# Graph attention with a mixture of experts: the adjacency conversion and the mean of the setup placed elsewhere

### Which function is being tuned?

```python
def _L0_gnn_ref(x, adj, W_w, W_b, a):        # x is layer-normalised, [4096, 256]
    h = (x @ W_w.T + W_b).reshape(Bn, H, D)                      # H = 8, D = 32
    a_src, a_dst = (a[:D, 0], a[D:, 0])
    s_src = jnp.einsum('bhd,d->bh', h, a_src)
    s_dst = jnp.einsum('bhd,d->bh', h, a_dst)
    e = jax.nn.leaky_relu(s_src[:, None, :] + s_dst[None, :, :], negative_slope=0.2)
    e = jnp.where(adj[:, :, None] == 0, jnp.float32(-1000000000.0), e)
    attn = jax.nn.softmax(e, axis=1)
    h_prime = jnp.einsum('ijh,jhd->ihd', attn, h).reshape(Bn, H * D)
    return jax.nn.elu(h_prime)
...
x = x + _L0_gnn_ref(_layernorm(x, axis=-1), adj, ...)
x = x + _L0_ffn_ref(_layernorm(x, axis=-1)[None], ...)[0]
```

### What does the change do?

- Staging: nine buffers instead of two. Two are the old ones, two lie in the mask ring, two in the value buffer, three in parts of the transposed input that projected tiles no longer need.
- Conversion of the 16 first pairs: ten by ScalarE (function Sign), seven of them in the setup and three in head 0; six by VectorE in head 0. The first two pairs of the second block are converted in head 1 instead of head 0.
- The 32 mean products leave the projection: eight in head 0, four in each of heads 1 to 6. The copy of the mean moves to head 7.
- The weights are prepared ahead of the first statistics, and the projection no longer waits for the identity matrix at its start. Six accumulators are in use instead of five.
- Head 0's value columns are made in two halves; those of later heads one head later, written straight to the buffer that TensorE reads, and still stored for the later blocks.
- The small constant loads go after pair 11.

```diff
+PAIR_BUF = [0, 1, 2, 3, 4, 5, 6, 7, 8, 0, 1, 6, 7, 8, 0, 1]
+ACT_PAIRS = [0, 1, 2, 3, 4, 5, 6, 7, 9, 11]
+ACT_EARLY = {3: [0], 4: [1], 5: [2], 6: [3, 4], 7: [5]}
+ACT_LATER = {1: [7], 2: [9], 3: [11]}
+DVE_PAIRS = [n for n in range(NPAIR) if n not in ACT_PAIRS]
+MEAN_OF = [range(0, 8)] + [range(4 * h + 4, 4 * h + 8) for h in range(1, 7)] + [range(0)]
...
-    h_ps_buf = [acc[q][k] for q in range(2) for k in range(3)][0:5]
-    hm_acc = acc[1][2]
+    h_ps_buf = [acc[0][2], acc[1][0], acc[1][1], acc[1][2], acc[0][0], acc[0][1]]
+    hm_acc = aux[1]
...
+        def first_pair(n):
+            k = PAIR_BUF[n]
+            if k >= 6:
+                sp.wait_ge(S["h_ps"], 8 * (k - 6) + 8)
+            if PAIR_USE[n]:
+                pair_made(sp, max(i for i in range(n) if PAIR_BUF[i] == k))
+            load_pair(0, n, k)
...
-            last = nc.tensor.matmul(hm_acc[:, 0:D], ones[:, :], hp[:, t, :], start=(t == 0), stop=(t == NT - 1))
+
+        def add_to_mean(t):
+
+            last = nc.tensor.matmul(hm_acc[:, 0:D], ones[:, :], hp[:, t, :], start=(t == 0), stop=(t == NT - 1), skip_group_check=True)
...
             for n in range(NG):
+                if g < H and n < len(MEAN_OF[g]):
+                    add_to_mean(MEAN_OF[g][n])
...
+        def convert_first(n):
+            k = PAIR_BUF[n]
+            act.wait_ge(adj_in[k], PAIR_USE[n] * 16 + 16)
+            act.wait_ge(S["stats_ok"], 2 * n + 2)
+            nc.scalar.activation(mask[0][:, 2 * n:2 * n + 2, :], stage[k].bitcast(U32), ACT.Sign, scale=-1.0, saturate=False).then_inc(S["aconv"], 1)
...
+            for n in ACT_EARLY.get(k, []):
+                convert_first(n)
...
-                if b == 0 and h + 2 < H and n == (5 if h else 7):
-                    v_high(h + 2)
+                if 0 < g < H - 1 and n == 5:
+                    v_high(g + 1)
+                if g == 0:
+                    for m in ACT_LATER.get(n, []):
+                        convert_first(m)
...
-            if t >= CONV_T and t % 2 and t < CONV_T + 2 * CONV_N:
-                n = (t - CONV_T) // 2
-                convert(0, n, n % 2, n // 2 * 16 + 16)
...
+                if first and n == 0:
+                    v_first(0)
+                    v_first(1)
+                if first:
+                    for m in DVE_PAIRS:
+                        if m // 2 == n + 2 or n == 0 and m < 4:
+                            convert(0, m, PAIR_BUF[m], PAIR_USE[m] * 16 + 16)
...
+                if g == 1 and n < 2:
+                    convert(1, n, n, PAIR_BUF.count(n) * 16 + 16)
```

More of the change, by code:

```diff
@@ L61 @@
 LG = 4
+PAIR_BUF = [0, 1, 2, 3, 4, 5, 6, 7, 8, 0, 1, 6, 7, 8, 0, 1]
+PAIR_USE = [PAIR_BUF[:n].count(k) for n, k in enumerate(PAIR_BUF)]
+ACT_PAIRS = [0, 1, 2, 3, 4, 5, 6, 7, 9, 11]
[3 more added lines that the diff above has]
+MEAN_OF = [range(0, 8)] + [range(4 * h + 4, 4 * h + 8) for h in range(1, 7)] + [range(0)]
 LATE_OF = {6: [0], 7: [1, 2, 3], 8: [4], 11: [5, 6, 7], 12: [8, 9, 10], 13: [11, 12, 13], 14: [14, 15, 16], 15: [17, 18, 19]}
@@ L150, in layer @@
         fw = sb("fw", [P, 2, NT, H])
-        lnc = sb("lnc", [P, 1])
+        lnc = sb("lnc", [P, 2])
     with ExitStack() as second:
@@ L171, in layer, with stage_at @@
     x_sb = region(6 * EW * 2, NT * D, F32).rearrange("p (t d) -> p t d", d=D)
-    stage = region(home(E) * 2, STAGE * 2 * BI, I32).rearrange("p (k a i) -> p k a i", k=STAGE, a=2)
+    def stage_at(byte):
+        return region(byte, 2 * BI, I32).rearrange("p (a i) -> p a i", a=2)
+    stage = [stage_at(home(E) * 2 + k * 8 * BI) for k in range(STAGE)]
+    stage += [stage_at(3 * EW * 2 + NT * BI + k * 8 * BI) for k in range(2)]
+    stage += [stage_at(WBUF + k * 8 * BI) for k in range(2)]
     rows16 = region(6 * EW * 2, NT * RW, F16).rearrange("p (t c) -> p t c", c=RW)
@@ L189, in layer @@
     xt_sb = flat[:, 0:NT * BI].bitcast(F32).rearrange("p (c n) -> p c n", c=DC)
+    stage += [xt_sb[:, :, k * BI:(k + 1) * BI].bitcast(I32) for k in range(3)]
     hp = hext[:, :, S0:CW]
@@ L229, in layer @@
     ee = rr
-    names = """w_in a_in ident_ok stats_ok var_ok std_ok h_ps h_ok sT_ps sT_ok wa_ps wa_ok dmx_ok dmxa_ok fw_in
-        fw_ok be_ok dcur_ok v32_ok vhi_ok vb_ok v_st v_out d_ok d_out hm_ps hm_ok dch pch conv_ok dve_t act_t m_ready pe_done
+    names = """wn_in wx_in wb_in aconv v0_ok vhi0 a_in ident_ok stats_ok var_ok std_ok h_ps h_ok sT_ps sT_ok wa_ps wa_ok dmx_ok dmxa_ok fw_in
+        fw_ok be_ok dcur_ok v32_ok vhi_ok vb_ok v_st d_ok d_out hm_ps hm_ok dch pch conv_ok dve_t act_t m_ready pe_done
         comb_ok bm_ok hp_ok z_ok z_out whi_ok wlo_ok rr_ok ee_ok x2_ok st2_ok hm_in hp3_ok ach
@@ L243, in layer @@
     v_in = [sem(f"v_in{q}") for q in range(2)]
+    d_in = [sem(f"d_in{q}") for q in range(2)]
+    v_out = [sem(f"v_out{q}") for q in range(2)]
     st_out = [sem(f"st_out{k}") for k in range(2)]
     sc_in = [sem(f"sc_in{q}") for q in range(2)]
-    adj_in = [sem(f"adj_in{k}") for k in range(STAGE)]
+    adj_in = [sem(f"adj_in{k}") for k in range(len(stage))]
     late_in = [sem(f"late_in{k}") for k in range(4)]
@@ L255, in v_dst, with pair_made @@
     def v_dst(h):
-        v = v_cur[:, h, :, :] if h < 2 else v16
-        return v.rearrange("p t (s l c) -> p t s l c", s=2, l=2)
+        return v_cur[:, h % 2, :, :].rearrange("p t (s l c) -> p t s l c", s=2, l=2)
+    def pair_made(eng, n):
+        if n in ACT_PAIRS:
+            eng.wait_ge(S["aconv"], ACT_PAIRS.index(n) + 1)
+        else:
+            eng.wait_ge(S["conv_ok"], DVE_PAIRS.index(n) + 1)
     def units_of(g):
@@ L290, in _, with load_pair @@
     def _(sp):
-        sp.dma_start(wn_sb[:, :, :], w_n.rearrange("(c p) n -> p c n", p=P)).then_inc(S["w_in"], 16)
-        sp.dma_start(wext[:, :, S0:CW], w_t.rearrange("(c p) n -> p c n", p=P)).then_inc(S["w_in"], 16)
+        sp.dma_start(wn_sb[:, :, :], w_n.rearrange("(c p) n -> p c n", p=P)).then_inc(S["wn_in"], 16)
+        sp.dma_start(wext[:, :, S0:CW], w_t.rearrange("(c p) n -> p c n", p=P)).then_inc(S["wx_in"], 16)
+        def load_pair(b, n, k):
+            sp.dma_start(stage[k], adj_v[bass.ds(b, 1), n].rearrange("a p k i -> (a p) k i")).then_inc(adj_in[k], 16)
+        def first_pair(n):
[5 more added lines that the diff above has]
+            load_pair(0, n, k)
         for k in range(4):
@@ L295, in _ @@
             sp.dma_start(x_sb[:, k * 8:k * 8 + 8, :], x[k * 1024:(k + 1) * 1024, :].rearrange("(t p) d -> p t d", p=P)).then_inc(x_in[k], 16)
[L297 to L305, removed]
-            if n == 12:
[L307 to L312, removed]
+            if k:
+                first_pair(k - 1)
+        for n in range(3, 7):
+            first_pair(n)
+        for k in range(2):
+            sp.wait_ge(st_out[k], 16)
+        for q in range(2):
+            sp.dma_start(s_cur[:, q, :], s_dram[q:q + 1, 0:BI].broadcast_to([P, BI])).then_inc(sc_in[q], 16)
+        for n in range(7, NPAIR):
+            if n == 12:
+                sp.dma_start(wgf, w_route.rearrange("(c p) e -> p c e", p=P)).then_inc(S["wg_in"], 16)
+                sp.dma_start(bg_sb, b_route.rearrange("(a e) -> a e", a=1).broadcast_to([P, E])).then_inc(S["cst_in"], 16)
+                sp.dma_start(b1_sb[:, :], b1_all.rearrange("(g p) -> p g", p=P)).then_inc(S["b1_in"], 16)
+            first_pair(n)
+        for k in range(2):
+            sp.wait_ge(st_out[k], 16 * (NT // 8))
         sp.wait_ge(S["d_ok"], 1)
@@ L343, in _ @@
                     for k in range(2):
-                        sp.wait_ge(S["conv_ok"], g * 2 + NPAIR - 1 + k)
+                        if g:
+                            sp.wait_ge(S["conv_ok"], g * 2 + len(DVE_PAIRS) - 1 + k)
+                        else:
+                            pair_made(sp, NPAIR - 2 + k)
                         load_pair(b + 1, 2 * h + k, k)
@@ L351, in _ @@
                     sp.wait_ge(S["v_st"], 32)
-                if b == 0 and h + 2 < H:
-                    sp.wait_ge(S["vb_ok"], h + 3)
-                    sp.dma_start(v_dram[h + 2], v16.rearrange("p t c -> p (t c)")).then_inc(S["v_out"], 16)
+                if 0 < g < H - 1:
+                    sp.wait_ge(S["vb_ok"], g + 2)
+                    sp.dma_start(v_dram[g + 1], v_cur[:, 1 - q, :, :].rearrange("p t c -> p (t c)")).then_inc(v_out[1 - q], 16)
                 if g == H - 1:
@@ L363, in _ @@
                 if g == 3 * H:
-                    sp.wait_ge(S["conv_ok"], NB * NPAIR)
+                    sp.wait_ge(S["conv_ok"], len(DVE_PAIRS) + (NB - 1) * NPAIR)
                     for k in range(WB):
@@ L371, in _ @@
                     b2, h2 = (g + 2) // H, (g + 2) % H
-                    if b == 0 and h + 2 < H:
-                        sp.wait_ge(S["v_out"], 16 * (h + 1))
                     sp.wait_ge(S["pe_done"], g * NG + NG)
-                    sp.dma_start(v_cur[:, q, :, :].rearrange("p t c -> p (t c)"), v_dram[h2]).then_inc(v_in[q], 16)
```

(157 more changed lines are left out.)

1 line of the change is left out of this document (removed).

### What does the profiler show before the change?

How to read it: one execution, slowest core, us unless ns; L and a number is a source line. 1 busy time by engine, 2 the same in 40 slices (tenths; PEclk the granted TensorE clock), 3 DMA queues, 4 the chain that set the end, 5 groups by cost and what they waited for, 6 DMA issues and landing times.

```text
span 1502.6 us, 54952 instructions
## 1 busy us (share of the span) xinstructions
PE 1409.4 (94%) x22674; PEld 1321.6 (88%) x22675; DVE 1186.1 (79%) x2084; ACT 1094.0 (73%) x1424; POOL 196.3 (13%) x160
## 2 busy tenths in 40 slices
PE   6848999999999999999999999989999999999997
PEld 4648999999999899999999998879899898989996
DVE  4789999999999999999999967566655565655554
ACT  0079999999999999999999976759543343434332
POOL 0000000000000000000000005443032222323232
PEclk9969999999999999999999999999999999999999
DMA  9774646466565646554121214367432232323220
GB/s 296 273 252 178 224 166 229 146 223 207 195 245 178 237 165 237 195 186 174 54 97 47 82 43 157 127 187 259 136 52 42 40 50 41 54 42 52 43 47 7
DMA packets 94773, 212.78 MB, mean 142 GB/s; under 512 B 24001, under 2 KB 57282, under 8 KB 89602
## 3 DMA queue, kind: packets, MB, share of 16 engines
q1 hardware_dynamic: 79744, 193.11, 37.2%
q0 software_dynamic: 14304, 16.87, 6.5%
q10 hardware_dynamic: 546, 0.13, 0.1%
HBM read 169.21 MB, written 42.68 MB: 141 GB/s over the span
## 4 chain that ended last, share of the span: by engine, by line
PE 44%; ACT 40%; DVE 9%; issue 5%; DMA 2%; POOL 0%; POOLq 0%; DVEq 0%; SPq 0%; ACTq 0%
ACT w_sb L773 36%; PE acc L600 18%; PE acc L585 17%; PE acc L616 4%; PE acc L618 2%; DMA w_sb<-adj_t 2%; PE aux L574 1%; DVE w_sb L983 1%; DVE w_sb L1219 1%; ACT w_sb L702 1%; DVE w_sb L868 1%; PE acc L519 1%; DVE stats L836 1%; ACT w_sb L696 1%; DVE hh L1288 1%
## 5 line engine op out<-in xcount | busy, mean ns | idle before, releaser
L616 PE MATMUL acc<-w_sb 128*128 128x132 f16 x8192 | 736.6, 223 | 51.8 <-DVE w_sb L1219 33.7
L616 PEld LDWEIGHTS acc<-w_sb 128*128 128x128 fp8e4 x8192 | 722.0, 98 | 62.5 <-DVE w_sb L1219 41.9
L773 ACT ACTIVATE w_sb<-w_sb,d_cur 128x1024 fp8e4<-128x1024 f32 x704 | 738.0, 1159 | 1.3 <-PE acc L618 1.3
L618 PE MATMUL acc<-w_sb 128*128 128x66 f16 x8192 | 733.3, 193 | 3.3 <-issue 2.7
L618 PEld LDWEIGHTS acc<-w_sb 128*128 128x128 fp8e4 x8192 | 721.5, 98 | 4.9 <-issue 4.8
L725 ACT ACTIVATE hf<-acc,b_sb 128x256 f32<-128x256 f32 x440 | 186.6, 480 | 302.7 <-PE acc L585 299.0
L1219 DVE TENSOR_TENSOR w_sb<-w_sb 128x1024 uint32<-128x1024 uint32 x256 | 312.9, 1222 | 14.5 <-ACT w_sb L773 13.5
L600 PE MATMUL acc<-w_sb,hh 128*128 (+1 forms) x2640 | 298.3, 273 | 6.5 <-DVE hh L1288 6.4
L585 PE MATMUL acc<-xt,w_sb 128*128 128x256 f16 x2640 | 297.2, 273 | 0.0
L600 PEld LDWEIGHTS acc<-w_sb,hh 128*128 128x128 f16 x2640 | 255.4, 98 | 36.9 <-DVE hh L1288 7.2
L585 PEld LDWEIGHTS acc<-xt,w_sb 128*128 (+1 forms) x2640 | 258.2, 98 | 29.8
(11 more groups left out here) (181 smaller groups left out, 657.3 us busy)
## 6 DMA issues: line engine op xcount, KB each, us to landing
w_sb<-adj_t SPq DMA_DIRECT2D x64, 1024.0 KB, 9.7
w_sb<-v_dram SPq DMA_DIRECT2D x30, 1056.0 KB, 4.8
w_sb<-s_dram SPq DMA_DIRECT2D x32, 512.0 KB, 6.1
hext<-w_all SPq DMA_DIRECT2D x20, 512.0 KB, 5.1
xs<-xs_dram SPq DMA_DIRECT2D x39, 258.0 KB, 2.7
v_dram<-w_sb SPq DMA_DIRECT2D x8, 1056.0 KB, 4.0
w_sb<-w_all SPq DMA_DIRECT2D x16, 512.0 KB, 4.3
w_dram<-w_sb SPq DMA_DIRECT2D x16, 512.0 KB, 2.9
```

What stands on the lines that cost most here:

```text
L616: nc.tensor.matmul(acc_tile(q, it, 0, VW), m_ring[:, slot, it * P:(it + 1) * P], v_cur[:, q, j, :], start=(j == 0 and it % 3 == 0), stop=F ...
L618: last = nc.tensor.matmul(acc_tile(q, it, 2 * VC, VW), mask[b % 2][:, j, it * P:(it + 1) * P], v_cur[:, q, j, 2 * VC:VW], start=False, sto ...
L773: nc.scalar.activation(m_ring[:, j % (RING * GJ), :], s_cur[:, q, :], ACT.Relu, bias=d_cur[:, q, 1, j:j + 1], scale=STEP, saturate=False). ...
```

### How long did it take before?

| | before |
|---|---|
| device time, median of 3 (lowest to highest) | 1506.19 us (1505.86 to 1507.2) |
| the profiled execution | 1504.98 us, span 1502.6 us |
| PE, DVE, ACT busy, share of the span | 94%, 79%, 73% |
| projection: first matmul to last mean product | 19.9 to 74.9 us |
| value columns of head 0 begin | 78.6 us |
| TensorE busy 80 to 90, 90 to 100, 100 to 110 us | 0.00, 8.49, 5.59 us |
| granted clock 80 to 90, 90 to 100, 100 to 110, 110 to 120 us | 0.50, 0.71, 0.66, 1.00 |
| weighted matmuls done by 200 us | 2036 of 16384 |

### Did it help?

New time over old: 0.9917, so faster.

The changed kernel takes 1493.06 us, median of four runs (1492.59 to 1495.87), where the kernel before took 1506.03 us beside it (1505.41 to 1507.2). The ratio is 0.9917 with a 95% interval of 0.99 to 0.9934: 13 us faster, where 22 us were forecast.

A forecast was written before the change was run, and what follows sets the result against it. No engine is full in the first 125 us; mean products, conversions and two-buffer staging hold the projection, ScalarE paces early heads. -18 - 4 - 6 + 3 + 2 + 1.5, about -22 us, gives 1484 us, between 1471 and 1498.

The forecast's parts named there:

- Projection shortened by 18 us, begun 4 us sooner: Projection: 32 tiles need about 36 us instead of 54.6; reordered weight preparation and no identity wait start it 4 us sooner.
- The grounds for it: Projection: tiles held by mean products (18.8 us of TensorE), ten VectorE conversions (12.2 us) and staging with two buffers.
- Head 0 shortened by 6 us: Head 0: chain loses the 8.01 us wait for a pair; ScalarE gets three conversions, one head's value columns leave; 6 us saved.
- Mean products in heads 0 to 6, 3 us of coupling: Early heads: four mean products bring TensorE to about 23 us a head beside ScalarE's 25; coupling loses 3 us in all.
- Value copy in head 6, 2 us: Head 6: one value copy on ScalarE moves there from head 0 and adds 2 us.
- Two more conversions in head 1, 1.5 us: Head 1: two more conversions add 1 to 2 us, entered in the sum as 1.5.
- the way to a slower kernel: Seven heads: engines wait for each other 4 us or more each, late pairs hold head 0; near 1515 us; slower: 0.04.

### Why was the prediction right about the setup and promised 9 us too much?

**The main cause.** The kernel became 13 us faster (ratio 0.9917, interval 0.99 to 0.9934) because head 0 starts 21.0 us earlier: its first weighted matmul moved from 90.07 to 69.05 us. Head 0 itself gave back 3.5 us of this, head 1 3.1 us and head 6 2.8 us. Of the 21.0 us, 5.0 us come from the earlier first eviction (22.24 to 17.20 us) and 16.1 us from a shorter projection (51.6 us from the first to the last eviction, now 35.5 us); the way from the last eviction to the first weighted matmul stayed 16 us. The projection was held by two things in turn: TensorE's mean products, and VectorE's waits for pairs of the adjacency in two staging buffers. Moving only the mean products out of the old kernel's projection brought the first weighted matmul 0.3 us forward and no measurable time (ratio 0.999, 0.9978 to 1.0002), since VectorE, in order, still stood for pairs: its waits for TensorE fell by 2.2 us and those for pairs rose from 6.5 to 7.7 us. Putting the mean products back into the changed kernel's projection, with five accumulators as before, cost 8.5 us at the first weighted matmul and gave 1499.53 us; the other 12.5 us of the 21.0 us stayed. How these 12.5 us split between the nine buffers and the rest of the change no run separates, but for the 5.0 us of the earlier start.

**Projection shortened by 18 us, begun 4 us sooner: right.** Measured 16.1 and 5.0 us, 21.0 us at the first weighted matmul against 22 forecast; the two small misses partly cancel. A tile does cost about 1.0 us of TensorE, as forecast. The 54.6 us taken for the old projection should read 55.0 us.

**The grounds for it were only half right.** The forecast named mean products, conversions on VectorE and shallow staging as one sum. The move of the conversions was not needed for the time: with six of ScalarE's ten pairs given back to VectorE in the projection, and nine buffers kept, the first weighted matmul came at 69.88 us and the time was 1491.44 us. VectorE then paid 4.0 us in the projection, and ScalarE saved 3.2 us between the last eviction and head 0, as it no longer had conversions ahead of the exponentials. What counted, as far as the waits show, was that a pair had landed when its conversion came up: with nine buffers the six conversions stood 0.0 us for transfers, with two buffers ten stood 6.5 us. The Trainium skill, in Perfetto Trace Analysis, section Optimization Strategy, says that the same gap repeating on an engine "can mean there isn't enough SBUF/PSUM for the next tile to be allocated". The trace before agrees: VectorE stood 0.9 to 1.5 us ahead of five of the ten conversions. Here the gap stood on VectorE, through which every tile has to pass as well.

**Head 0 shortened by 6 us: wrong, and this is the step that failed.** From its first weighted matmul to its eviction head 0 took 37.8 us before and 41.3 us after: 3.5 us longer, a miss of 9.5 us. The other misses nearly cancel, so this one is as large as the whole error of 9 us. The forecast took the 8.01 us that a pair's transfer has on the chain for time that head 0 would lose. The transfer did leave the chain, but VectorE had worked during most of it and stood only 2.54 us for the pair. VectorE and ScalarE of the kernel before (start us, us, line, names, forms, count, and in brackets the idle time):

```profile
101.87 1.23 DVE L868 TENSOR_SCALAR w_sb<-w_sb 128x2048 uint8<-128x2048 int32 x1 [2.54 <-DMA w_sb<-adj_t]
```

```profile
97.57 2.05 ACT L696 ACTIVATE w_sb<-w_sb 128x2112 f16<-128x2112 f32 x1 [6.00 <-DVE w_sb L900]
```

In both kernels VectorE comes to the eviction of head 0 straight from its own work, without a wait, so its time accounts for head 0. Before, it was busy 34.9 us and idle 2.9 us in this stretch; after, busy 32.2 us and idle 9.0 us. So the work fell by only 2.7 us: one head's value columns left, about 4.8 us, but one more conversion and part of head 0's own columns came in. Even without any idle time head 0 would have become only 5.5 us shorter. Instead the idle time rose by 6.2 us, because ScalarE and VectorE now wait for each other in turn. ScalarE stood 5.07 us for the value columns of head 1, placed in group 2 of VectorE's program, and VectorE then stood 6.83 us for ScalarE's comparisons of group 3, while TensorE was busy 1.49 us in 80 to 90 us. With these columns alone made in group 1 the kernel took 1486.53 us, ratio 0.9873 (0.9856 to 0.9889): ScalarE's stop fell to 0.29 us, VectorE's idle time in head 0 to 4.3 us, and head 0 and the last head came 4.4 us sooner, though head 0 began 0.4 us later. So 4.8 of the 9.5 us of the miss were this order of two programs, which a run shows. The other 4.7 us are read from the accounts and not shown by a run: VectorE's work fell by 2.8 us there and not by 6, and its idle time was still 1.5 us above the old one. ScalarE's three conversions, which the forecast took to be paid by the value copy that left, are 5.4 to 5.7 us of work between comparisons; how much of the idle time they cause stays open. The old trace already showed ScalarE standing 6.00 us for head 1's columns, as in the row above, and the forecast never followed the two programs against each other.

**Mean products in heads 0 to 6, 3 us of coupling: too high.** Heads 2 to 5 went from 24.89 to 25.02 us each, 0.5 us in all. TensorE just had room for them under ScalarE's 25 us a head: its busy time in 160 to 280 us rose from 112.1 to 118.2 us.

**Value copy in head 6, 2 us: a little too low.** Head 6 went from 22.19 to 25.01 us, 2.8 us; its four mean products lie in this as well.

**Two more conversions in head 1, 1.5 us: mechanism half seen.** Head 1 went from 25.44 to 28.50 us, 3.1 us. Three conversions of 1.22 us stand between the two evictions instead of two; the rest is a wait of VectorE for a pair of the next block, 2.26 us against 0.46 us before. In the chain SyncE asks for that pair only when a store of value columns of 13.55 us has landed.

**The range held the time** (1471 to 1498 us), and the way to a slower kernel, engines coupled by 4 us in each of seven heads, did not come: heads 2 to 5 were coupled by 0.1 us each.

### What carries over to other kernels?

When a stage shows several causes of delay on one in-order engine, don't add up what each would save: here one part alone was worth 0.3 us, and the same part 8.5 us once the staging was deep enough. Before a transfer's time on the chain is booked as saved, read how long the engine really stood for it, here 2.54 us of 8.01 us. Then lay the programs of the two engines side by side and see which of them stands next, for the work of one may be placed behind the other's. When transfers are late, more buffers can matter more than a free engine: ask whether the next load could even have been asked for.

### What was not expected of the hardware?

ScalarE's Sign turned 2048 int32 words a partition into the 8-bit mask in 1.9 us, VectorE's comparison with a multiplication in 1.22 us. Sign ran under both tables that the setup uses: the changed kernel's trace has two table loads there, at 2.38 us ahead of the square roots and at 45.80 us (1283 ns) ahead of the exponentials, and conversions before and behind the second one. The Trainium skill, in ScalarE: Activation LUTs, section Table sets: the hidden batching unit, says that functions are loaded in named sets and that cheap ones, such as copy and abs, are in every set; Sign behaved like one of these here.

Moving three small constant loads out of the way of the pairs in the old kernel changed nothing (1505.39 us, ratio 1.0001, interval 0.9991 to 1.0011). With them, the transfers ran at 138 GB/s from 30 to 40 us; without them at 156 GB/s, with the DMA engines busy for 0.44 of that time. The room was there, and nothing could use it.
